# VectorE's loop in an attention and feed-forward kernel: the round's end moved, and the statistics of x grouped

**Profiler page.** How to read it: one execution, slowest core, us unless ns; L and a number is a source line. 1 busy time by engine, 2 the same in 40 slices (tenths; PEclk the granted TensorE clock), 3 DMA queues, 4 the chain that set the end, 5 groups by cost and what they waited for, 6 DMA issues and landing times.

```text
span 1851.5 us, 26182 instructions
## 1 busy us (share of the span) xinstructions
PE 1804.5 (97%) x7820; PEld 1466.9 (79%) x7820; DVE 1188.7 (64%) x2713; ACT 745.3 (40%) x1313; POOL 965.7 (52%) x1094
## 2 busy tenths in 40 slices
PE   7989999999999999999999999999999999999998
PEld 5667887887888788788878887887888788788887
DVE  4756666666666666666666666666666666666654
ACT  4333344433344433344433444433344433344431
POOL 2355555555556455556555555555556455556551
PEclk8989999999999999999999999999999999999999
DMA  5144454554454444454545454554454444454522
GB/s 188 56 104 119 117 129 81 117 121 114 118 127 93 108 121 118 115 128 89 114 117 118 119 129 83 115 120 114 119 129 92 106 120 118 114 124 94 114 51 67
DMA packets 843236, 205.53 MB, mean 111 GB/s; under 512 B 790795, under 2 KB 790795, under 8 KB 843169
## 3 DMA queue, kind: packets, MB, share of 16 engines
q1 hardware_dynamic: 843168, 204.90, 47.3%
HBM read 73.71 MB, written 33.55 MB: 58 GB/s over the span
## 4 chain that ended last, share of the span: by engine, by line
PE 86%; DVE 5%; SPq 4%; issue 3%; DMA 1%; ACT 1%; POOL 1%; DVEq 0%; POOLq 0%; ACTq 0%
PE bank_af L891 12%; PE bank_af L893 11%; PE bank_af L892 11%; PE bank_gv L891 11%; PE bank_gv L893 10%; PE bank_gv L892 10%; PE bank_s L893 6%; PE bank_s L892 6%; PE bank_s L891 6%; SPq L251 4%; DVE rows_blocks L651 1%; DVE stats L632 1%; DVE gT_lo L742 1%; DVE pT_lo L624 1%; DVE x_sb L724 1%
## 5 line engine op out<-in xcount | busy, mean ns | idle before, releaser
L374 ACT ACTIVATE row<-x_sb,offset,rstd 128x512 f32<-128x512 f32 x128 | 104.1, 814 | 368.0 <-POOL offset L551 368.0
L547 POOL TENSOR_TENSOR rstd<-var_eps,minus_half 128x1 f32<-128x1 f32 x128 | 70.2, 549 | 307.0 <-DVE var_eps L731 307.0
L891 PE MATMUL bank_gv<-xnT_hi,m_hi 128*128 128x512 f32 x512 | 206.0, 402 | 23.6 <-DVE gT_lo L742 18.2
L532 POOL TENSOR_TENSOR ctx_lo<-ctx_raw,ctx_hi 128x512 fp32r<-128x512 f32 x128 | 163.7, 1301 | 101.0 <-DVE pT_lo L624 79.3
L891 PE MATMUL bank_af<-v_hi,pT_hi 128*128 128x512 f32 x512 | 201.2, 393 | 6.3 <-DVE v_lo L624 4.1
L891 PE MATMUL bank_gv<-wv_hi,ctx_hi 128*128 128x512 f32 x512 | 202.2, 395 | 2.5
L651 DVE STREAM_TRANSPOSE rows_blocks<-row 128x512 f32<-128x512 f32 x248 | 174.8, 705 | 45.1 <-ACT row L374 38.0
L542 POOL TENSOR_TENSOR x1T_lo<-x1T_lo,x1T_hi 128x512 fp32r<-128x512 f32 x124 | 157.7, 1294 | 87.3 <-ACT x1T_hi L412 87.1
L892 PE MATMUL bank_gv<-xnT_lo,m_hi 128*128 128x512 f32 x512 | 202.2, 395 | 0.0
L893 PE MATMUL bank_gv<-xnT_hi,m_lo 128*128 128x512 f32 x512 | 202.2, 395 | 0.0
L891 PE MATMUL bank_af<-wf_hi,x1T_hi 128*128 128x512 f32 x512 | 200.0, 391 | 1.9 <-DVE x1T_lo L624 1.9
(11 more groups left out here) (118 smaller groups left out, 3687.8 us busy)
## 6 DMA issues: line engine op xcount, KB each, us to landing
x_sb<-in_x SPq DMA_DIRECT2D x128, 256.0 KB, 3.3
ctx_raw<-in_ctxT SPq DMA_DIRECT2D x32, 1024.0 KB, 7.1
out<-x_sb SPq DMA_DIRECT2D x128, 256.0 KB, 2.0
xnT_lo<-xn_blocks SPq DMA_DIRECT2D x496, 64.0 KB, 2.1
x1T_lo<-rows_blocks SPq DMA_DIRECT2D x496, 64.0 KB, 2.1
pT_lo<-rows_blocks SPq DMA_DIRECT2D x496, 64.0 KB, 2.1
x_sb<-in_wq SPq DMA_DIRECT2D x4, 256.0 KB, 5.5
x_sb<-in_wk SPq DMA_DIRECT2D x4, 256.0 KB, 6.2
```

The lines of the kernel that those rows point to most:

```text
L374: act.activation(row[:, j % 2, :], x_sb[:, slot, j, :], ACT.Identity, bias=offset1[:, j:j + 1], scale=rstd1[:, j:j + 1]).then_inc(xn1_set, 1)
L532: pool.tensor_tensor(ctx_lo[:, c, :], ctx_raw[:, c, :], full(ctx_hi[:, c, :]), ALU.subtract).then_inc(ctx_lo_set, 1)
L547: pool.tensor_tensor(rstd1[:, j:j + 1], var_eps1[:, j:j + 1], minus_half[:, :], ALU.pow).then_inc(rstd1_set, 1)
L891: pe.matmul(bank_[:, :], l_hi, r_hi, start=(c == 0), stop=False)
```

**Old kernel.**

- time, median of 3 runs: 1850.11 us
- profiled execution, its own time: 1853.33 us
- its span: 1851.5 us
- TensorE matmul (PE) busy: 1804.5 us, 97%
- VectorE (DVE) busy: 1188.7 us, 64%
- GpSimd (POOL) busy: 965.7 us, 52%
- ScalarE (ACT) busy: 745.3 us, 40%
- chain that ended last: PE 86%, DVE 5%, SPq 4%, issue 3%

**Task.**

```python
def reference(x, ctx, Wq, bq, Wk, bk, Wv, bv, W, b, lora_down, lora_up, down_aux, up_aux):
    xn = layernorm(x)
    q = xn @ Wq.T + bq
    k = ctx @ Wk.T + bk
    v = ctx @ Wv.T + bv
    x1 = x + softmax(q @ k.T) @ v            # no scale on the scores
    delta = up_aux @ (lora_up @ (lora_down @ down_aux))
    xn1 = layernorm(x1)
    return x1 + xn1 @ W.T + b + xn1 @ delta.T
```

**Patch.** In VectorE's program the step now ends after the last y of the batch before (the residual sum behind the feed-forward). The work on x1 of a batch (the sum, its statistics, the turns of tiles 0 and 1) stands at the head of the next step, and for the last batch behind the loop. The order of these instructions among themselves is the same, but for one wait of the first turn that falls away. The statistics of the next x are taken in another order: the pass over one tile stands ahead of the second gT_lo and the passes over three tiles ahead of the third. Their four aggregations, and two small steps that are now as wide as four columns instead of eight of one column, follow behind the third gT_lo. GpSimd waits for the two wide steps.

```diff
@@ -508,8 +508,8 @@
                                    ).then_inc(wqk_lo_set[e], 1)
 
             def rstd_of_x(b):
-                pool.wait_ge(eps_set, count(b, NT - 1))
-                pool.wait_ge(minus_mean_set, count(b, NT - 1))
+                pool.wait_ge(eps_set, b + 1)
+                pool.wait_ge(minus_mean_set, b + 1)
                 pool.tensor_tensor(rstd[:, :], var_eps[:, :], minus_half[:, :].to_broadcast([P, NT]), ALU.pow
                                    ).then_inc(rstd_set, 1)
                 pool.wait_ge(rstd_set, b + 1)
@@ -630,12 +630,14 @@
             def stats_of_x(b, slot, j):
                 dve.wait_ge(x_in[j], (b + 1) * DMA)
                 dve.bn_stats(stats[:, j, :], x_sb[:, slot, j, :]).then_inc(stats_set, 1)
-                aggregation_waits(stats_set, count(b, j))
-                dve.bn_aggr(mean_var[:, j, :], stats[:, j, :]).then_inc(mean_set, 1)
-                dve.wait_ge(mean_set, count(b, j))
-                dve.tensor_scalar(var_eps[:, j:j + 1], mean_var[:, j, 1:2], EPS, None, ALU.add
-                                  ).then_inc(eps_set, 1)
-                dve.tensor_scalar(minus_mean[:, j:j + 1], mean_var[:, j, 0:1], -1.0, None, ALU.mult
+
+            def means_of_x(b):
+                aggregation_waits(stats_set, count(b, NT - 1))
+                for j in range(NT):
+                    dve.bn_aggr(mean_var[:, j, :], stats[:, j, :]).then_inc(mean_set, 1)
+                dve.wait_ge(mean_set, count(b, NT - 1))
+                dve.tensor_scalar(var_eps[:, :], mean_var[:, :, 1], EPS, None, ALU.add).then_inc(eps_set, 1)
+                dve.tensor_scalar(minus_mean[:, :], mean_var[:, :, 0], -1.0, None, ALU.mult
                                   ).then_inc(minus_mean_set, 1)
 
             def dot_of_x(b, slot, j):
@@ -664,9 +666,6 @@
 
             def turn_x1(b, j):
                 dve.wait_ge(xn1_set, count(b, j))
-                if j == 0 and not (isinstance(b, int) and b == 0):
-
-                    dve.wait_ge(pT_in, b * MOVES)
                 turn(rows_blocks, j, row[:, j % 2, :], x1_turned)
 
             def y_of(b, slot, j):
@@ -679,6 +678,8 @@
                 if e < 2:
                     stats_of_x(0, 0, 2 * e)
                     stats_of_x(0, 0, 2 * e + 1)
+                if e == 1:
+                    means_of_x(0)
                 dve.wait_ge(wqk_hi_set, 2 * e + 1)
                 lo_of(wq_lo[:, e, :], wq_raw[:, e, :], wq_hi[:, e, :], wqk_lo_set[e])
                 if e >= 2:
@@ -772,6 +773,10 @@
                             dve.wait_ge(q_dot_set, b + 1)
                         stats_of_x(b + 1, next_slot, j)
 
+                def means_of_next():
+                    if not last:
+                        means_of_x(b + 1)
+
                 def dot_of_next(j):
                     if not last:
                         dot_of_x(b + 1, next_slot, j)
@@ -788,18 +793,24 @@
                 if first:
                     dve.wait_ge(g_bias_set, NT)
                 if not first:
+                    x1_and_its_stats(b - 1, past_slot, 0)
+                    x1_and_its_stats(b - 1, past_slot, 1)
+                    turn_x1(b - 1, 0)
+                    x1_and_its_stats(b - 1, past_slot, 2)
+                    turn_x1(b - 1, 1)
+                    x1_and_its_stats(b - 1, past_slot, 3)
                     turn_x1(b - 1, 2)
                 lo_of_g(0)
                 if not first:
                     turn_x1(b - 1, 3)
                     stats_of_next(0)
-                    stats_of_next(1)
                 else:
                     for c in range(NT):
                         dve.wait_ge(wv_hi_set, c + 1)
                         lo_of(wv_lo[:, c, :], wvT_raw[:, c, :], wv_hi[:, c, :], wv_lo_set)
                 lo_of_g(1)
                 if not first:
+                    stats_of_next(1)
                     stats_of_next(2)
                     stats_of_next(3)
                 else:
@@ -808,6 +819,8 @@
                     for j in range(NT):
                         dot_of_x(b, slot, j)
                 lo_of_g(2)
+                if not first:
+                    means_of_next()
                 lo_of_g(3)
                 if first:
                     wf_sums()
@@ -857,19 +871,15 @@
                     y_of(b - 1, past_slot, 0)
                     y_of(b - 1, past_slot, 1)
                     for c in range(NT):
+
                         lo_of_p(c)
                     y_of(b - 1, past_slot, 2)
                     y_of(b - 1, past_slot, 3)
-                x1_and_its_stats(b, slot, 0)
-                x1_and_its_stats(b, slot, 1)
-                if not last:
-                    turn_x1(b, 0)
-                x1_and_its_stats(b, slot, 2)
-                if not last:
-                    turn_x1(b, 1)
-                x1_and_its_stats(b, slot, 3)
+
 
             every_batch(dve, step)
+            for j in range(NT):
+                x1_and_its_stats(B - 1, (B - 1) % 3, j)
 
             def last_lo_of_x1(j):
                 dve.wait_ge(x1T_hi_set, count(B - 1, j))
```

**Outcome.** Faster: a run takes 1.8% less time than it did.

The kernel after takes 1816.08 us (median of 5 runs, 1813.98 to 1817.27), the kernel before on the same chip 1850.02 us; the ratio is 0.982, with a 95% interval of 0.9807 to 0.9833. It is 33.9 us faster.

The account below looks back on a forecast made before the run. The prediction took TensorE to bound the kernel and summed 1850 - 20 (the jump) - 11 (the statistics) = 1819 us, with a range of 1814 to 1831 us.

Parts of the forecast that it names:

- TensorE bounds the kernel with 54.4 us a round: TensorE's products follow 2.72 us apart, so 20 take 54.4 us; rounds take 54.86 us, the jump's round 56.88 us.
- nearly all of 2.02 us goes in each of 10 jumps: Loop's jump in VectorE's program: its round's excess of 2.02 us over other rounds nearly vanishes, 20 us in all.
- VectorE stands still for 2.79 us at the jump: Between x1's last tile's statistics and its turn; moved ahead of the first x1, the standstill sticks out about 0.7 us.
- The hiding itself: Jump moved behind the last y, where VectorE waits 2.08 us for TensorE anyway; about 0.7 us sticks out.
- the prediction's 0.9 us: Behind the first x1: the next output tile needs that bank only 0.9 us after x1 is done.
- the statistics win 11 us of at most 13: Second and third gT_lo about 1 us earlier, most of 0.45 us in some 30 rounds; means some 0.4 us later.
- the term of the jump: Loop's jump, moved ahead of the first x1: nearly all of 2.02 us saved in 10 jumps, 20 us.
- that of the statistics: Statistics regrouped around the second and third gT_lo: 13 us at most saved in some 30 rounds, counted as 11.
- late means push the copies of P: On the queue, xn's later copies delay P and y by 2 us in 30 rounds, costing 60 us; slower: chance 0.04.

**Why the time was right and not every reason for it.**

The main cause of the 33.9 us: VectorE's instruction fetch at the loop's jump is gone, and small steps no longer stand ahead of what TensorE waits for. The first is worth 17 us: the kernel before with nothing but 40 idle instructions (semaphore increments that nobody waits for) added ahead of its loop took 1831.48 us in place of 1848.73, and its instruction packets fell from 58 to 12. The second is worth 14 us on top of it: the regrouped statistics, with the loop placed so that it needs no fetch either, took 1817.43 us. The sum, 31 us, lies within the interval of the whole change, 30.9 to 35.7 us. In the other order the shares differ: the regrouped statistics with the fetch left in took 1829.17 us in place of 1849.03, 20 us less, as they also take away the second of TensorE's two waits behind the late jump, 0.60 us a turn.

- That TensorE bounds the kernel with 54.4 us a round, and that what is over that is lost to VectorE, was right. After the change every round from the fifth batch on takes 54.40 us, but for one of 54.42.
- That nearly all of 2.02 us goes in each of 10 jumps, 20 us in all, was right in the 2.02 us and wrong in the count. The round with the jump fell from 56.88 us to the pace of the others, but a loop of 10 turns jumps back nine times, and the trace of before has nine standstills. That is 18 us, and 17 us were measured for it alone.
- That VectorE stands still for 2.79 us at the jump, and that the new place, where it waits 2.08 us for TensorE anyway, hides all but 0.7 us of this, is the step that failed. It took the standstill for a property of the jump. In the kernel after there is none to hide: the first x1 (the residual sum of the attention) behind the jump waits 2.08 us, as it does where no jump is. What was missed is in the page before: 58 instruction packets, one of them inside the standstill. Instructions came to VectorE in packets of 8 KB, about 128 instructions each. The loop before has 359 instructions and by the packets' times touches four such blocks, with five packets a turn; the new one has 326, begins earlier in the program, touches three, and no packet is fetched between its first turn and its end.
- The hiding itself would have worked as reckoned. With 40 idle instructions ahead of the new loop the fetch came back (57 packets), x1 came 0.62 us late after each jump, and the time was 1816.19 us, no longer than without it. The margin was larger than the prediction's 0.9 us: in the trace of before this x1 is done at 936.37 us and the next product in its bank starts at 938.08, 1.7 us later. So the moved round has two ways to win the same 17 us (alone, with the fetch still there, it took 1831.25 us), and in the kernel after only the absence of the fetch is at work; the statistics in a loop that needs no fetch, with the round's end in its old place, took 1817.43 us.
- That the statistics win 11 us of at most 13, because the means come later, was a little small. The means do come later (the queue's copies of xn, the normalized x, started 0.99 us before the first maximum of the scores and now start 0.61 us before it), but nothing was waiting for them: they still end 0.7 us ahead of the copies of P, the weights of the attention. The whole of 54.86 - 54.40 = 0.46 us went in some 30 rounds, 14 us.
- That 1819 us came so near to 1816 was in part luck: the term of the jump was some 3 us too large (20 against 17) and that of the statistics 3 us too small (11 against 14), and the two cancel.
- That late means push the copies of P, and the time ends at 1879 us, would have needed 2 us more a round. The shift was 0.4 us and the queue had 1 us.

What stays open: the shifts tried would come out the same if the engine held two blocks of 256 instructions instead of four of 128. The single 8 KB packets, 125 and 131 instructions apart, speak for the smaller block; no run was made to part the two. Open is also what VectorE waits for where it goes on into a new block without a jump: with the loop before shifted by 20 instructions 0.50 us of idle time stood there, and the kernel took 1854.89 us in place of 1849.03.

**What to carry to other kernels.**

Where an engine stands still at a loop's jump for a microsecond or more and the profile calls it issue, look at the instruction queue's packets and count the loop's instructions before moving work around it: shifting the loop with a few idle instructions, or making it shorter, may take the standstill away at its old place. A change that shortens or moves code can win or lose time by this alone, so two versions of a kernel are best compared with their instruction packets beside them. Small steps of a few columns each belong behind the one result that the bounding engine waits for, not ahead of it.

**What the runs showed of the hardware.**

- A jump back cost VectorE 2.8 us with an instruction fetch and about 0.3 us without one (0.31 us in the kernel before with 40 instructions added).
- Which of the two it was hung on where the loop lay: the same loop of 359 instructions fetched 58 packets where it was, 57 when shifted by 20 instructions and 12 when shifted by 40, and the kernel took 1850.02, 1854.89 and 1831.48 us (1849.03 and 1848.73 us unshifted, measured beside the last two).
- Idle time without a jump stood at a row that is, by the count, the first of a block of 128 instructions: 0.50 us in the kernel shifted by 20, where an instruction packet starts 0.7 us after it, and 0.26 us in the kernel shifted by 40, where none does. The cause isn't shown.
- GpSimd's loop jumps as often as VectorE's and has 165 instructions; in the kernel before the row behind its jump shows only 0.25 us of issue.
